# Order of the weight split in the routed experts of the second layer

**Profiler page.** The page is one execution under the profiler, slowest core; times in us unless marked ns, Lnnn a source line. Parts: engine busy times, 40 slices in busy tenths (PEclk is TensorE's granted clock), DMA queues, the critical chain, the costliest instruction groups (busy, mean ns, idle before and its releaser), DMA issues.

```text
span 1144.9 us, 15165 instructions
## 1 busy us (share of the span) xinstructions
PE 1053.4 (92%) x5109; PEld 776.6 (68%) x5109; DVE 654.9 (57%) x1357; ACT 442.0 (39%) x609; POOL 318.5 (28%) x243
## 2 busy tenths in 40 slices
PE   4999999799999999997999999999499999999995
PEld 4656455688788889874767657475377777777773
DVE  3788888444345554435866566133366666666662
ACT  1545441133334443321343332110265555555552
POOL 0000000245455555640020022002134343443442
PEclk8999999999999999998999999899799999999998
DMA  9520012899999999848023042078323332333330
GB/s 315 200 102 19 19 67 85 296 280 257 321 270 273 262 272 263 225 69 298 17 32 116 10 47 24 32 313 286 137 50 58 63 67 56 69 60 65 66 60 9
DMA packets 57100, 158.40 MB, mean 138 GB/s; under 512 B 11795, under 2 KB 12307, under 8 KB 51616
## 3 DMA queue, kind: packets, MB, share of 16 engines
q1 hardware_dynamic: 32000, 90.11, 23.7%
q0 software_dynamic: 21056, 44.66, 20.2%
q10 hardware_dynamic: 3968, 22.66, 5.5%
HBM read 116.20 MB, written 45.80 MB: 142 GB/s over the span
## 4 chain that ended last, share of the span: by engine, by line
PE 58%; DVE 19%; DMA 9%; issue 4%; ACT 4%; DVEq 2%; POOL 1%; ACTq 1%; SPq 0%; POOLq 0%
PE pb L547 11%; PE pb L395 8%; DVE parts L1010 8%; PE pb L397 7%; PE pb L396 7%; PE pb L649 5%; PE pb L690 4%; DMA big<-hn_rows,big 4%; PE pb L498 3%; DVE inner L1022 2%; PE pb L466 2%; DVE big L1018 2%; PE pb L402 2%; DVEq L1448 2%; DVE big L1010 2%
## 5 line engine op out<-in xcount | busy, mean ns | idle before, releaser
L547 PE MATMUL pb<-big 128*128 128x192 f32 x1024 | 174.0, 329 | 7.4 <-DVE big L1022 6.1
L547 PEld LDWEIGHTS pb<-big 128*128 128x128 f32 x1024 | 168.9, 191 | 14.2 <-issue 11.8
L1010 DVE TENSOR_TENSOR parts<-w,parts 128x1408 fp32r<-128x1408 f32 x78 | 127.5, 1635 | 32.7 <-DVE big L1010 20.1
L1527 POOL DMA_INDIRECT out<-big x39 | 91.9, 2357 | 175.3 <-ACT big L990 169.9
L395 PE MATMUL pb<-bigr 128*128 128x512 f32 (+2 forms) x320 | 131.3, 410 | 1.3 <-DVE big L1014 0.9
L1500 POOL DMA_INDIRECT acc_rows<-big x64 | 93.9, 1467 | 123.3 <-ACT big L842 109.5
L395 PE MATMUL pb<-parts,turned 128*128 128x352 f32 x312 | 107.7, 345 | 21.2 <-DVE parts L1010 20.0
L1484 POOL DMA_INDIRECT big<-hn_rows,big x64 | 61.7, 964 | 234.2 <-DVE big L1018 207.7
L397 PE MATMUL pb<-bigr 128*128 128x512 f32 (+2 forms) x320 | 126.8, 396 | 0.0
L396 PE MATMUL pb<-bigr 128*128 128x512 f32 (+2 forms) x320 | 126.7, 396 | 0.0
L977 ACT ACTIVATE parts<-w 128x1408 fp32r x78 | 107.9, 1383 | 16.6 <-PE pb L397 10.0
(11 more groups left out here) (147 smaller groups left out, 1552.7 us busy)
## 6 DMA issues: line engine op xcount, KB each, us to landing
big<-in_we SPq DMA_DIRECT2D x32, 1024.0 KB, 8.3
rawr<-in_we SPq DMA_DIRECT2D x32, 512.0 KB, 5.1
w<-in_we ACTq DMA_DIRECT2D x1, 8704.0 KB, 33.5
hn_rows<-big SPq DMA_DIRECT2D x32, 256.0 KB, 2.4
big<-acc_rows SPq DMA_DIRECT2D x32, 256.0 KB, 4.2
acc_rows<-big SPq DMA_DIRECT2D x28, 256.0 KB, 2.6
w<-in_we ACTq DMA_DIRECT2D x1, 6528.0 KB, 28.4
big<-in_x SPq DMA_DIRECT2D x4, 1024.0 KB, 15.5
```

The costliest lines, as they stand in the source:

```text
L547: r = e.matmul(ps[:, m * CAP:(m + 1) * CAP], WR[b % 4][:, at_:at_ + 128], XT[b % 2][:, k, :], start=(k == 0), stop=(k == 3))
L1010: e.tensor_tensor(out_, x, y, op).then_inc(s_dve, c.up())
L1527: e.indirect_dma_start(OUT, bass.IndirectOffsetOnAxis(ap=IDI[:, b:b + 1], axis=0), YS1[b % 3], None, compute_op=ALU.add, bounds_check=2047 ...
```

**Timings so far.**

- time, median of 3: 1150.91 us
- profiled execution: its own time: 1146.67 us
- profiled execution: span: 1144.9 us
- PE busy in the span: 1053.4 us (92%)
- DVE busy in the span: 654.9 us (57%)
- ACT busy in the span: 442.0 us (39%)
- PE busy from 902 to 958 us (fourth stage): 53.03 us of 56.00
- DVE busy there: 36.41 us of 56.00
- granted clock of PE there: 1.00
- granted clock of PE from 804.0 to 818.2 us (transition): 0.59

**Reference program.**

```python
def _L1_ffn_ref(hidden_states, router_w, gate_w, up_w, down_w, ...):
    probs = softmax(x @ router_w.T)
    topk_w, topk_idx = jax.lax.top_k(probs, 2)
    topk_w = topk_w / jnp.sum(topk_w, axis=-1, keepdims=True)
    ...
    for gw, uw, dw, ce in experts:
        out = jax.nn.silu(x @ gw) * (x @ uw) @ dw
        acc = acc + ce[:, None] * out
    return acc + shared
```

**Change tried.** In the fourth stage's list of VectorE, both low parts of the next tile's weights stand behind `mult`, and the copy of the inner rows comes after them. For the first tile, the high part of the gate weights stands ahead of `turnt` on ScalarE, and its low part ahead of `turnt` on VectorE; that high part now waits for the weights, the list of slots and the last down product of the third stage, and no longer for the ends of all third-stage lists and for the output stores. TensorE's third-stage list ends in 14 more matmuls of the identity with itself (`rest.41`, into a bank that nothing reads).

```diff
-PE_3 = "rest.34 ... down3.3.3 rest.40 turnl1"
+PE_3 = "rest.34 ... down3.3.3 rest.40 turnl1 rest.41"
...
     (4, 5, ('pt', 3), None),
+    (14, 5, ('pt', 3), None),
 ]
...
-        act4 = "turnt.0 wht.0.0 wht.0.1 " + words(lambda n: f"silut.{n} " + (f"turnt.{n + 1} wht.{n + 1}.0 wht.{n + 1}.1 " if n + 1 < NT else "") + (f"yt.{n - 1}" if n else ""), NT) + f" yt.{NT - 1}"
-        dve4 = "turnt.0 wlt.0.0 wlt.0.1 " + words(lambda n: (f"turnt.{n + 1} " if n + 1 < NT else "") + f"mult.{n} " + (f"wlt.{n + 1}.0 " if n + 1 < NT else "") + f"flipt.{n} " + (f"wlt.{n + 1}.1" if n + 1 < NT else ""), NT)
+        act4 = "wht.0.0 turnt.0 wht.0.1 " + words(lambda n: f"silut.{n} " + (f"turnt.{n + 1} wht.{n + 1}.0 wht.{n + 1}.1 " if n + 1 < NT else "") + (f"yt.{n - 1}" if n else ""), NT) + f" yt.{NT - 1}"
+        dve4 = "wlt.0.0 turnt.0 wlt.0.1 " + words(lambda n: (f"turnt.{n + 1} " if n + 1 < NT else "") + f"mult.{n} " + (f"wlt.{n + 1}.0 wlt.{n + 1}.1 " if n + 1 < NT else "") + f"flipt.{n}", NT)
...
                 elif kind == "wht":
-                    if b == 0:
+                    if b == 0 and j == 0:
                         e.wait_ge(l_w1, 64)
+                        e.wait_ge(s_dve, dv("slots"))
+                        e.wait_ge(s_pe, pe("down3", 3, 3))
+                    elif b == 0:
                         e.wait_ge(s_pe, pe_end3)
                         e.wait_ge(s_dve, dve_end3)
                         e.wait_ge(l_o[0], 128)
```

More of the change, by code:

```diff
@@ L63 @@
 SP_1 = "acc2.1 acc2.0 hn.0.0 hn.0.1 acc2.2 acc2.3 hn.0.2 hn.1.0 hn.1.1 hn.2.0 hn.2.1 acc.3.0 acc.0.0 hn.3.0 hw.0 hn.0.3 hn.3.1 hn.2.2 hn.1.2 acc.0.1 hn.3.2 hn.1.3 hw.1 acc.3.1 hn.3.3 acc.3.2 acc.3.3 acc.0.2 hn.2.3 hw.3 hw.2 acc.1.0 acc.1.1 acc.0.3 acc.2.0 acc.2.1 acc.1.2 acc.1.3 acc.2.2 acc.2.3"
-PE_3 = "rest.34 gates.0 upps.0 rest.35 gates.1 kflip.0 upps.1 rest.36 flip3.0.0 downs.0 flip3.0.1 downs.1 flip3.0.2 downs.2 flip3.0.3 downs.3 route1.0 up3.0.0 gate3.0.0 up3.0.1 routet1.0 aflip.0 gate3.0.1 gate3.0.2 up3.0.2 ascore.0 up3.0.3 gate3.0.3 count1.0 up3.0.4 gate3.0.4 pflip.0 gate3.0.5 av.0 down3.0.0 flip3.1.0 down3.0.1 kflip.1 flip3.1.1 down3.0.2 aflip.1 flip3.1.2 flip3.1.3 ascore.1 down3.0.3 gate3.1.0 up3.1.0 pflip.1 gate3.1.1 up3.1.1 up3.1.2 gate3.1.2 av.1 gate3.1.3 route1.1 up3.1.3 gate3.1.4 kflip.2 gate3.1.5 aflip.2 up3.1.4 ascore.2 routet1.1 down3.1.0 rest.37 pflip.2 down3.1.1 av.2 count1.1 down3.1.2 flip3.2.0 flip3.2.1 kflip.3 down3.1.3 aflip.3 flip3.2.2 flip3.2.3 ascore.3 route1.2 gate3.2.0 routet1.2 up3.2.0 gate3.2.1 pflip.3 up3.2.1 count1.2 gate3.2.2 av.3 up3.2.2 up3.2.3 gate3.2.3 gate3.2.4 flip3.3.0 flip3.3.1 up3.2.4 flip3.3.2 flip3.3.3 gate3.2.5 route1.3 down3.2.0 down3.2.1 down3.2.2 routet1.3 gate3.3.0 down3.2.3 up3.3.0 gate3.3.1 up3.3.1 up3.3.2 gate3.3.2 gate3.3.3 count1.3 up3.3.3 rest.38 gate3.3.4 gate3.3.5 up3.3.4 rest.39 down3.3.0 down3.3.1 down3.3.2 down3.3.3 rest.40 turnl1"
@@ new lines @@
+PE_3 = "rest.34 gates.0 upps.0 rest.35 gates.1 kflip.0 upps.1 rest.36 flip3.0.0 downs.0 flip3.0.1 downs.1 flip3.0.2 downs.2 flip3.0.3 downs.3 route1.0 up3.0.0 gate3.0.0 up3.0.1 routet1.0 aflip.0 gate3.0.1 gate3.0.2 up3.0.2 ascore.0 up3.0.3 gate3.0.3 count1.0 up3.0.4 gate3.0.4 pflip.0 gate3.0.5 av.0 down3.0.0 flip3.1.0 down3.0.1 kflip.1 flip3.1.1 down3.0.2 aflip.1 flip3.1.2 flip3.1.3 ascore.1 down3.0.3 gate3.1.0 up3.1.0 pflip.1 gate3.1.1 up3.1.1 up3.1.2 gate3.1.2 av.1 gate3.1.3 route1.1 up3.1.3 gate3.1.4 kflip.2 gate3.1.5 aflip.2 up3.1.4 ascore.2 routet1.1 down3.1.0 rest.37 pflip.2 down3.1.1 av.2 count1.1 down3.1.2 flip3.2.0 flip3.2.1 kflip.3 down3.1.3 aflip.3 flip3.2.2 flip3.2.3 ascore.3 route1.2 gate3.2.0 routet1.2 up3.2.0 gate3.2.1 pflip.3 up3.2.1 count1.2 gate3.2.2 av.3 up3.2.2 up3.2.3 gate3.2.3 gate3.2.4 flip3.3.0 flip3.3.1 up3.2.4 flip3.3.2 flip3.3.3 gate3.2.5 route1.3 down3.2.0 down3.2.1 down3.2.2 routet1.3 gate3.3.0 down3.2.3 up3.3.0 gate3.3.1 up3.3.1 up3.3.2 gate3.3.2 gate3.3.3 count1.3 up3.3.3 rest.38 gate3.3.4 gate3.3.5 up3.3.4 rest.39 down3.3.0 down3.3.1 down3.3.2 down3.3.3 rest.40 turnl1 rest.41"
```

**Predicted.** The prediction took TensorE to have nearly no slack in the fourth stage, that slack ended by VectorE's low parts. Loop 15 us plus transition 3.5 us made 18.5 to 19 us: 1150.9 less 19 is 1132 us, range 1126 to 1141.

**Outcome.** New time over old: 0.977, so faster.

The changed kernel takes 1123.82 us (median of 4 runs, 1120.68 to 1124.40) against 1149.68 us for the kernel before (4 runs, 1148.37 to 1151.64): 25.9 us less, a ratio of 0.977 with a 95% interval of 0.975 to 0.979. It is faster, and by more than forecast; the range ended at 1126 us.

What follows compares the result with a forecast made beforehand.

Steps and rivals of the forecast that it cites:

- that wait: Fourth-stage loop: the up product waits 0.40 us for a low part that VectorE starts only after the copy of inner rows.
- the forecast's term: Fourth-stage loop: first matmuls of gate and up idle about 0.39 us a tile; removing this over 38 tiles gives 15 us.
- The second way to the same term: Fourth-stage loop, one timeline tile: without the up product's wait it falls from 7.81 to about 7.41 us.
- TensorE's own work: Fourth-stage tile: about 7.41 us, what is left of 7.81 us once the up product no longer waits.
- The transition: Before the first gate product: gate weights split early leave only the rows' low part ahead of it, 3.5 us less.
- an idle stretch: Transition into the fourth stage: the 14 extra matmuls fit into idle time of TensorE; no gain was put on them.
- the way to a slower end: Fourth-stage loop: gate product waits next, last copy delays next rows' low part 0.5 us a tile; about 1166 us; slower 0.03.

**Why the prediction was right in its main mechanism and wrong in its size.**

The change moved one VectorE step in the repeated loop of 39 tiles (the copy of inner rows, from between the two low parts of the weights to behind both) and split the first tile's gate weights earlier, with 14 filler matmuls on TensorE. It was forecast at 1132 us, 1126 to 1141, and took 1123.8 us: 25.9 us less than before, where 19 us were forecast.

**The main cause is the order in the loop.** The kernel before with nothing but the new order was 22.8 us faster than without it in the series of runs in which it was tried, and its tiles followed each other every 7.37 us in place of 7.93. The up product of a tile had waited for the low part of its weights, and that low part for a copy that no one needed yet, which itself waited for TensorE's turn of the inner rows. This is shown from both sides: with that copy made twice, a tile of the old order grows by 0.69 us (one run), and one of the new order by 0.02.

**The forecast named that wait and took its size from the wrong rows; this is the step that failed.** It said that the first matmuls of gate and up idle 0.39 us a tile, from the idle time listed for them in the groups of instructions, and counted 15 us for 38 tiles. What the change gave back was 0.54 us a step, 20.1 us in 37 steps. The reason is in the records of the matmuls: one of 352 columns lasts 0.32 us, and the next one starts 0.16 us after it has started, so the records lie over each other, and idle time is counted only from the end of the last record. In the kernel before, the turn of the rows began at 1035.91 and the up product at 1036.74 us, 0.83 us later, with 0.23 us listed as idle:

```profile
1035.91 0.60 PE L402 MATMUL pb<-big 128*128 128x128 f32 x4
1036.74 0.40 PE L395 MATMUL pb<-parts,turned 128*128 128x352 f32 x1 [0.23 <-DVE parts L1010]
```

After the change the turn began at 835.51 and the up product at 835.86, 0.35 us later. So 0.48 us were lost and 0.23 were listed. Over all tiles, the distance from the start of the turn to the start of the up product fell from 0.88 to 0.35 us on average, where 0.26 us were listed as idle ahead of the up product. The other 0.13 us a tile of the forecast's term belong to the gate product, and there nothing came back: it starts 0.49 us after the turn of the inner rows in the kernel before and 0.48 us after it in the changed one. The rows of the weight loads came much closer to the loss than those of the matmuls. Over the stretch from 860 us on, the weight loads idled 24.4 us behind low parts before the change and 7.0 us after it, 0.72 and 0.21 us a tile. The difference is 0.51 us, and the tiles drew together by 0.54. With the copy doubled in the old order they idled 49.7 us, 0.68 us a tile more than without, and the tiles grew by 0.69.

The Trainium skill ("TensorE: Matmul & The Clock Gate", Single matmul latency and Back-to-back issue gap) has a single bf16 matmul of N columns last (398 + N) / 2.4 ns at the upper level of the clock, and an isolated next one start N / 2.4 + 2.5 ns after it. For 352 columns that is an estimate of 312 and 149 ns by that page of the Trainium skill; the trace comes near both, with 321 ns for the record, whose end the profile models, and about 160 ns from start to start.

**The second way to the same term came near by luck.** The forecast took one tile of 7.81 us and took off its listed wait of 0.40, which gave 7.41 us, "TensorE's own work". The changed tiles are 7.39 us apart, but two faults cancel in that. In that tile the up product started 1.00 us after the turn of the rows began, and after the change it is 0.35, so 0.65 us were lost there and not 0.40. In return the gate product of that tile came 0.25 us after the turn of the inner rows, and in most tiles of the changed kernel it comes 0.45 us after it. So the 7.39 us are not TensorE's own work alone: in each of 36 tiles of the changed kernel the gate product starts 0.09 to 0.11 us after its low part ends, however late that is. The starting point was a short tile, too. Over 37 steps the mean was 7.93 us, between 7.80 and 8.34.

**The transition was forecast at 3.5 us, and the clock, which the forecast left out, gave more in one pair of executions.** From the turn of the slot lists to the first gate product the kernel before took 11.1 us and the changed one 7.4, 3.7 us less. In a second series of runs it was 12.9 us with the new order of the loop alone and 9.4 with the new transition alone, 3.5 us less, and with the transition alone the median of the time fell by 2.9 us. So the size of the earlier start was right. In the traces of the first series the whole transition shrank by 6.4 us, though, and 2.7 of them came behind that start: the first gate product ran at the upper level of the clock with matmuls 0.16 us apart, where the kernel before had the lower level and 0.29. The forecast said only that the 14 filler matmuls fit into an idle stretch, and that held; what the clock is worth, it put at nothing. Whether the fillers gave it is not shown. In the second series the first gate product ran at the lower level with them and without them: 1133.95 us without, against 1133.08 us with them and with the copy doubled besides.

The path was not quite the one forecast, either. The forecast had only the low part of the rows left ahead of the first gate product. In all four traces with the early split the low part of the rows began 0.10 us after the low part of the gate weights had ended, and that one hung on the landing of the weights, which took 27.94 us in the changed kernel's profile and 30.89 with the copy doubled, in the second series. With the early landing TensorE idled 1.86 us ahead of the first gate product and the granted clock stayed at the upper level; with the late one it idled 4.05 us and the clock fell to the lower one.

Added up, the two traces show 20.1 and 6.4 us where the forecast had 15 and 3.5. The loop makes 5.1 us of the difference and the transition 2.9.

**Of the way to a slower end one half was there, and it cost nothing new.** It was that the gate product becomes the next one to wait and that the copy, now last, holds the low part of the next rows by 0.5 us a tile. The gate product does wait for its low part in the changed kernel: the weight loads idle 7.0 us behind it in some 33 tiles, 0.21 us a tile, of which the matmul rows list 0.9 us in all. It stands no later than before the change, however (0.48 us after the turn of the inner rows against 0.49). The copy does not hold that chain: even a doubled copy, 1.53 us long, left the tiles 7.41 us apart. No run tried what an earlier low part of the gate weights would gain.

**What to carry to other kernels.**

When a wait of TensorE is to be priced and its matmul records overlap, take the distance from start to start with and without the wait, over many repetitions of the loop, and not the idle time that the profile lists for the matmuls: here it listed 0.26 us of a loss of 0.53 at that place. The idle time listed for the weight loads came close, 0.51 us a tile between the two kernels where 0.54 were gained. In a fixed list of steps, a step stands best by when its consumer needs it; a step that itself waits for the bottleneck engine (the copy, for the turn) should not stand ahead of one that the bottleneck waits for next. Doubling a suspected step in both orders tells cheaply whether it lies on the path: here it cost 0.69 us a tile in the old order and 0.02 in the new one.

**What the runs showed of the hardware that was not expected.**

The granted clock of TensorE ahead of the fourth stage differed between executions with the same filler matmuls in place. In the changed kernel's profile TensorE was at the upper level when the first gate product began, after 1.86 us of idling; with the same fillers and the copy doubled it had reached the upper level too, then idled 4.05 us and began the gate product at the lower one (0.50 of full speed). With the same fillers and the old order in the loop the fillers themselves ran at the upper level, ended at 823.01 us, and the turn of the rows that began 2.2 us later ran at the lower one (1.12 us long against 0.66 in the changed kernel's profile). The first two differ by the landing of 6528 KB of weights, 27.94 us in one execution and 30.89 in the other, at the head of the chain that the gate product waited for. So fillers that hold the clock in one run need not do so in the next.
